# Experts: the subtraction for the low parts of the inner activations moves from GpSimd to VectorE

## The edit

The low part of a unit is subtracted on VectorE, in its order of instructions directly after `h_full` of the next unit, and the low part of the last unit after the last pass. GpSimd keeps `w_lo`. VectorE's own wait for `h_lo` goes; it now waits for `h_hi` ahead of the subtraction.

```diff
--- before.py
+++ after.py
@@ -769,10 +769,6 @@
                         s = split_of(i, u, more)
                         if s:
                             split(*s)
-                        h, c = u // IT, u % IT
-                        pool.wait_ge(*h_hi_ready(i, u + 1))
-                        pool.tensor_tensor(h_lo[:, h % 2, c], h_full[:, u % 2], h_hi[:, h % 2, c].bitcast(F32),
-                                           ALU.subtract).then_inc(h_lo_ready.sem, 1)
 
                 for n in range(3):
                     split(0, 0, n)
@@ -939,6 +935,14 @@
                                                         weight[:, i * PAIR + h // 2, n:n + 1], x_all[:, n, :], ALU.mult, ALU.add)
                     last.then_inc(y_added.sem, 1)
 
+                def low_of_hidden(n):
+
+                    u = n % UNITS
+                    h, c = u // IT, u % IT
+                    dve.wait_ge(h_hi_ready.sem, n + 1)
+                    dve.tensor_tensor(h_lo[:, h % 2, c], h_full[:, u % 2], h_hi[:, h % 2, c].bitcast(F32),
+                                      ALU.subtract).then_inc(h_lo_ready.sem, 1)
+
                 def add_y_before(i, u, b):
 
                     h = half_of(i, u) - 1
@@ -951,11 +955,11 @@
                         dve.wait_ge(*gate_tanh(i, u + 1))
                         dve.scalar_tensor_tensor(g_silu[:, u % 2], g_tanh[:, u % 2], 1.0, bank[u % 2][:], ALU.add,
                                                  ALU.mult).then_inc(gate_silu.sem, 1)
-                        if u >= 2 or not first:
-                            dve.wait_ge(*h_lo_ready(i, u - 1))
                         dve.wait_ge(*gate_silu(i, u + 1))
                         dve.scalar_tensor_tensor(h_full[:, u % 2], g_silu[:, u % 2], 0.5, bank[2 + u % 2][:],
                                                  ALU.mult, ALU.mult).then_inc(h_full_ready.sem, 1)
+                        if i * UNITS + u >= 1:
+                            low_of_hidden(i * UNITS + u - 1)
 
                         if first:
                             if u == 2:
@@ -980,6 +984,7 @@
                             add_y_before(i, u, 1)
 
                 passes(body)
+                low_of_hidden(PASSES * UNITS - 1)
                 lut_work(SLICES - 2)
                 for b in range(2):
                     add_y(PASSES - 1, HALVES - 1, b)
```

## What the kernel has to compute

```python
probs = jax.nn.softmax(x @ router_w.T, axis=-1)
w = _top_p_weights(probs, 0.9)
for e in range(8):
    g = jax.nn.silu(x @ gate_w[e].T)     # 256 -> 512
    u = x @ up_w[e].T                    # 256 -> 512
    y = g * u @ down_w[e].T              # 512 -> 256
    out = out + y * w[:, e:e + 1]
```

## The kernel as it stood

| what | us |
|---|---|
| time, median of 3 runs (lowest to highest) | 1527.29 (1523.53 to 1530.59) |
| the profiled execution, its time / its span | 1529.78 / 1528.0 |
| experts, from 540 to 760 us of the span: TensorE busy in a stretch of 20 us | 19.9 to 20.0 |
| the same stretches: VectorE busy | 13.2 to 15.9 |
| the same stretches: GpSimd busy | 5.5 to 12.6 |
| first matmul of gate or up (`L723`), idle before it, in the whole stage | 7.4, of it 6.7 for `h_full` |
| `h_lo` on GpSimd (`L774`), 64 instructions | 85.8, mean 1341 ns |
| lookup mask on VectorE (`L907`), 64 instructions | shortest 292 ns, median 305, longest 1406 |

### One profiled run, no edit

The page is one execution under the profiler, slowest core; times in us unless marked ns, Lnnn a source line. Parts: engine busy times, 40 slices in busy tenths (PEclk is TensorE's granted clock), DMA queues, the critical chain, the costliest instruction groups (busy, mean ns, idle before and its releaser), DMA issues. The chain is left out here.

```text
span 1528.0 us, 21970 instructions
## 1 busy us (share of the span) xinstructions
PE 1248.0 (82%) x7408; PEld 826.1 (54%) x7408; DVE 888.0 (58%) x1912; ACT 623.3 (41%) x1207; POOL 241.1 (16%) x232
## 2 busy tenths in 40 slices
PE   3786877977967899999957497988699877998886
PEld 1554654744736788888745143535355443653355
DVE  3454454454555677777744476677566574666622
ACT  4321321412413455565522054554354345544540
POOL 0000000000004355544333001200120002100000
PEclk8898997998986999999968589999999899999998
DMA  7001010010003111111013412332232213331100
GB/s 248 1 2 43 0 43 0 0 43 0 1 0 105 42 42 42 42 42 35 25 58 93 110 33 52 88 63 69 45 92 42 70 33 81 76 83 39 34 8 7
DMA packets 63349, 73.90 MB, mean 48 GB/s; under 512 B 12089, under 2 KB 49913, under 8 KB 63249
## 3 DMA queue, kind: packets, MB, share of 16 engines
q1 hardware_dynamic: 60528, 68.36, 17.5%
q10 hardware_dynamic: 2720, 4.26, 0.8%
HBM read 59.96 MB, written 12.46 MB: 47 GB/s over the span
## 5 line engine op out<-in xcount | busy, mean ns | idle before, releaser
L1685 DVE TENSOR_REDUCE chunk_max<-c_bank 128x1 f32<-128x512 f32 (+1 forms) x512 | 264.2, 566 | 148.9 <-PE c_bank L1921 147.1
L1515 ACT ACTIVATE probs<-c_bank 128x512 f32<-128x512 f32 x384 | 224.4, 599 | 301.2 <-PE c_bank L1945 298.7
L1921 PE MATMUL c_bank<-k_stack,q_stack 96*128 96x512 bf16 (+1 forms) x512 | 172.3, 364 | 40.7 <-DVE chunk_max L1685 21.1
L1945 PE MATMUL c_bank<-q_stack,k_stack 99*128 99x256 bf16 (+1 forms) x832 | 159.6, 282 | 39.4 <-DMA q_stack<-max_row 24.4
L1945 PEld LDWEIGHTS c_bank<-q_stack,k_stack 99*128 99x128 bf16 (+1 forms) x832 | 73.8, 102 | 125.7 <-issue 43.5
L1959 PE MATMUL c_bank<-probs,c_v 128*32 128x256 f32 (+1 forms) x1664 | 120.4, 406 | 3.2 <-ACT c_den L1504 1.8
L534 PE MATMUL a_bank<-a_XWkvT,lut_all 128*128 128x512 f32 (+1 forms) x208 | 110.7, 660 | 10.4 <-DMA lut_all<-in_ctxT 10.3
L1921 PEld LDWEIGHTS c_bank<-k_stack,q_stack 96*128 96x128 bf16 x512 | 51.3, 101 | 114.2 <-DVE chunk_max L1685 74.5
L723 PE MATMUL b_bank<-lnT_hi,w_hi 128*128 128x512 f32 x256 | 104.9, 410 | 7.4 <-DVE h_full L957 6.7
L724 PE MATMUL b_bank<-lnT_lo,w_hi 128*128 128x512 f32 x256 | 102.8, 402 | 0.0
L725 PE MATMUL b_bank<-lnT_hi,w_lo 128*128 128x512 f32 x256 | 102.7, 401 | 0.0
(11 more groups left out here) (261 smaller groups left out, 2314.9 us busy)
## 6 DMA issues: line engine op xcount, KB each, us to landing
k_stack<-k_parts SPq DMA_DIRECT2D x96, 128.0 KB, 4.3
k_parts<-k_part SPq DMA_DIRECT2D x24, 384.0 KB, 3.0
c_ctxT<-in_ctxT SPq DMA_DIRECT2D x5, 1601.0 KB, 7.0
k_stack<-k_parts SPq DMA_DIRECT2D x96, 72.1 KB, 2.7
lut_all<-in_ctxT SPq DMA_DIRECT2D x3, 1601.0 KB, 6.6
landing<-in_gateT SPq DMA_DIRECT2D x8, 512.0 KB, 3.9
landing<-in_upT SPq DMA_DIRECT2D x8, 512.0 KB, 4.8
landing<-in_downT SPq DMA_DIRECT2D x8, 512.0 KB, 5.8
```

The costliest lines, as they stand in the source:

```text
L1515: act.activation(probs[:, (g * PAIRS + b) % 2, t % 4].rearrange("p t s -> p (t s)"), score_bank(g, t)[:], ACT.Exp).then_inc(prob_ready.sem, 1)
L1685: dve.tensor_reduce(chunk_max[:, u % (2 * GROUP), c:c + 1], bank[MAX_BANKS[n % 3]][:, 0:width(c)], AX.X, ALU.max).then_inc(max_read.sem, 1)
L1921: pe.matmul(bank[MAX_BANKS[n % 3]][:, 0:width(c)], q_stack[0:STACK, g * GROUP + h, j * P:(j + 1) * P], k_stack[0:STACK, g % 2, h, c * CHUN ...
L1945: last = pe.matmul(score_bank(g, t)[0:m, e * SEQ:(e + 1) * SEQ], k_stack[0:DEEP, g % 2, h, tile * P:tile * P + m], q_stack[0:DEEP, g * GRO ...
```

## Expected

The prediction took TensorE to bound the expert stage, so that added waits lengthen the kernel. Its terms, 18 + 3 + 14 - 1 = 34 us of loss, led to a forecast of 1561 us, range 1540 to 1573.

## On the chip

Change in run time: +2.2%.

The kernel with the change took 1563.91 us (median of 4 runs, 1558.82 to 1566.32) against 1528.94 us of the kernel before (4 runs, 1523.53 to 1536.14): slower by 35 us, ratio 1.0221, 95% interval 1.0169 to 1.0274. The profiled execution took 1558.82 us, the shortest of the four, with a span of 1557.0 us.

A forecast was written before the change was run, and what follows sets the result against it.

The forecast's parts named there:

- TensorE bounds the stage: Expert stage: TensorE is busy practically throughout, so every added wait adds to the time; relieving GpSimd alone gains nothing.
- the hold in the third unit of a half (c = 2): Subtraction issued inside w_lo waits for its end; next h_full 1.4 us later, some 13 times, 18 us.
- the last low part of a half then comes 0.5 us too late for `down`: End of each half: h_lo ends 0.5 us after TensorE could begin down, 7 times, 3 us.
- The steps that it lists for this: Before down, from h_full's start to the last low part, 3.4 us: subtraction 0.6, y 0.8, g_silu 0.8, h_full 0.6.
- One of its rivals: Expert stage: w_lo holds nothing, but VectorE's order still costs the 0.5 us; near 1533 us, no separate chance given.
- where `w_lo` starts just ahead of the last subtraction of a half: At u = 4 and 12, the subtraction is held until w_lo ends: 2.3 us, six times, 14 us.
- some 1 us is given back at the router and at the end: Router and end: VectorE no longer meets h_lo on GpSimd; 2 us gain at most, entered as 1 in the sum.
- a VectorE operation that reads only SBUF is held: On VectorE: such an operation seems to stand still while GpSimd works; a 128x512 one took 1.66 us.
- the sum of 34 us: Whole kernel: predicted net loss, 18 + 3 + 14 - 1 = 34 us.
- the two large terms: Expert stage: 18 us from delayed h_full at c = 2, and 14 us from held subtractions at u = 4 and 12.
- VectorE has room for the work: VectorE gets 64 subtractions, 0.69 us each with GpSimd idle; with some 5 us in 20 free, the work fits.

## Review

### Why the prediction was right

The kernel with the change took 1563.9 us; the forecast was 1561 us, between 1540 and 1573. Main cause of the loss: GpSimd's `w_lo` (its subtraction for the low part of a weight matrix, 2.4 us each) holds up the new subtractions on VectorE, which read both inputs from SBUF. The number that shows it: with the change whole and only `w_lo` cut from 1024 to 64 columns after the first pass (the rest of these low parts is left out), the kernel took 1528.5 us, 35 us less and as much as before the change; the same cut in the kernel before gained only 4 us.

- The prediction said that TensorE bounds the stage and that every new wait is added to the time. It held: for a half of the tokens (four units of 128 inner features and one `down`) TensorE took 17.29 us before (677.44 to 694.73), and 19.09 (683.28 to 702.37) or 20.87 (702.37 to 723.24) after, 1.80 or 3.58 us more, which are the delays below.
- It said that the hold in the third unit of a half (c = 2), where `w_lo` runs as the subtraction is issued, delays the next `h_full` by 1.4 us, 13 times, 18 us. Measured: 1.38 us (4.84 against 3.46 between two `h_full`), 12 times, 17 us.
- It said that the last low part of a half then comes 0.5 us too late for `down`, 7 times, 3 us. Measured: 0.41 us (3.31 against 2.90 from gate to `down`), 7 times, 3 us. The steps that it lists for this add up to 2.8 us, where it says 3.4; the 0.6 of the first `h_full` is missing in the list, and the trace has 3.31 (682.54 to 685.85). One of its rivals keeps this cost without any hold (near 1533 us). It mostly goes with the hold, though: with `w_lo` cut to 64 columns in both kernels, `down` came 0.12 us later with the subtraction on VectorE (2.92 against 2.80 us), and the moved work cost 4.2 us in all. That is the part that isn't the hold.
- It said that where `w_lo` starts just ahead of the last subtraction of a half (u = 4 and 12 of a pass) it holds that low part itself, 2.3 us, six times, 14 us. Measured: 2.18 us (5.08 against 2.90), six times, 13 us. A seventh, in the first pass, cost nothing in the end: TensorE waited for the router behind it, and that wait got shorter (6.7 to 4.1 us).
- It said that some 1 us is given back at the router and at the end. It was, at the router: the first `h_full` that TensorE waits for there lets it start at 515.7 us against 517.5, of which 0.7 us lie ahead of the stage.
- It supposed that a VectorE operation that reads only SBUF is held, whatever the operation. That is too wide, though nothing in its sum hangs on it: inside a `w_lo` of 2.4 us a reduction and a reciprocal with one input in SBUF took their 0.2 us, and a multiplication with two, issued right behind them, 1.58 in place of 0.23.
- It has no term for TensorE's clock. After three of the six waits of 2.0 us the granted clock was 0.51 at first, and the half with such a dip took 1.5 us longer (22.37 against 20.87 us): 4.5 us in the profiled execution, which the sum of 34 us lacks. That forecast and measured time agree within 3 us is partly luck, as each of the two large terms was a little too large.

In the trace, 17 + 3 + 13 + 4.5 - 1 is 36.5 us, against the 36.0 by which the last `down` moved. The span itself grew by 29 us only, as the layers after the experts, which the change doesn't touch, were 7 us shorter in that execution; the medians differ by 35.

That VectorE has room for the work (its busy time was 15 of 20 us) was true and didn't help. And the relief was real: the longest mask fell from 1406 to 307 ns and the longest selection of the lookup table from 1598 to 499, once `h_lo` had left GpSimd. But both had fallen into VectorE's spare time, except for the mask in the third unit of a half, and there the subtraction took its place in the hold.

### What to carry to other kernels

Before work goes from GpSimd to VectorE, look at where the inputs of the moved instruction lie and at what GpSimd still runs at the moment when it will be issued: an instruction with two inputs, both in SBUF, waited out the GpSimd instruction in progress (here up to 1.9 us on top of 0.68), one with an input in PSUM didn't (0.69 us inside a `w_lo` of 2.4). With a single input in SBUF it depended on the instruction: the mask took 1.36 us in place of 0.30, a reciprocal its 0.20. Room in VectorE's busy share says nothing of this; the time between two links of the chain that TensorE waits for does. Where the GpSimd work has to stay, shorter instructions help: four of 256 columns in place of one of 1024 took `w_lo` from 2.4 to 3.3 us and the kernel from 1564 to 1534.5 us, still above the kernel before.

### What the runs showed of the hardware

Predicated copies were held up like the subtractions. Durations of those on VectorE, shortest, median and longest in ns, in the kernel before and in the changed one:

```profile
L912 DVE COPY_PREDICATED b_lnx<-lut_bit,b_lnx x32: 467/478/1598, 528.1 to 767.1; 128x288 f32<-128x288 int32 x32
```

```profile
L908 DVE COPY_PREDICATED b_lnx<-lut_bit,b_lnx x32: 469/480/491, 527.2 to 803.4; 128x288 f32<-128x288 int32 x32
```

Over all such copies in the stage the longest took 1598 ns before and 499 after, when the subtractions on GpSimd that they had met were gone.

The clock: waits of TensorE of the same 2.0 us were followed by the lower level three times out of six (at 624.55, 665.99 and 747.43 us, not at 544.62, 584.59 and 707.45), so a short wait can cost more than its own length, and whether it does can't be read from its length.
